# Layer norm centred in the weights, and its rows split after the transpose instead of before

## The diff under test

The mean is no longer subtracted from the rows. At the start PE multiplies the weights of keys, queries, values and up-projection by the matrix I - 1/64 (in two blocks of 64), and the split into parts takes these products. Variance is the mean of squares less the square of the mean, and ACT squares the rows of h themselves. The rows times the inverse root go to PE unsplit, two tiles side by side (tile s and tile s + 4), so that four fp32 transposes fill one bank: channels of the first half of the group in partitions 0 to 63, of the second in 64 to 127. ACT copies the high part out, DVE subtracts it from the bank into the low part. Products have 64 rows: high by high, low weights by high rows, high weights by low rows, each once for either half. The transposes and the split of the second norm move from the head of the expert network's iteration to the end of the iteration before it, into bank 3 between `weights_ch` and `conv_tok`. The up-projection runs by parts of the hidden layer, the first ahead of the scores.

```diff
     2: [("retrieved", 2), ("down_bias", 3), ("conv", 0)],
-    3: [("retrieved_tok", 2), ("weights_ch", 3), ("conv_tok", 0)],
-    4: [("ffn_in0", 3), ("up0", 3), ("up2", 3), ("attn_in0", 1), ("gate", 3), ("hidden0", 1), ("value0", 1),
-        ("phase_k", 1)],
-    5: [("ffn_in1", 3), ("up1", 3), ("up3", 3), ("attn_in1", 1), ("hidden1", 1), ("gate_tok", 3), ("value1", 1),
-        ("phase_q", 1)],
+    3: [("retrieved_tok", 2), ("weights_ch", 3), ("ffn_in", 2), ("conv_tok", 0)],
+    4: [("up0", 3), ("up2", 3), ("attn_in", 1), ("hidden0", 1), ("gate_tok", 3), ("value0", 1), ("phase_k", 1)],
+    5: [("up1", 3), ("up3", 3), ("gate", 3), ("hidden1", 1), ("value1", 1), ("phase_q", 1)],
     6: [("scores0_0", 2), ("scores1_0", 2), ("expert0", 3), ("expert2", 3), ("expert4", 3), ("expert6", 3)],
...
-        neg_mean = {s: sb(f"neg_mean{s}", [P, GT]) for s in (1, 2)}
+        mean_square = {s: sb(f"mean_square{s}", [P, GT]) for s in (1, 2)}
+        square_sums = {s: sb(f"square_sums{s}", [P, GT]) for s in (1, 2)}
         variance = {s: sb(f"variance{s}", [P, GT]) for s in (1, 2)}
         rstd = {s: sb(f"rstd{s}", [P, GT]) for s in (1, 2)}
-        centred = {s: sb(f"centred{s}", [P, GT, D]) for s in (1, 2)}
-        scaled = sb("scaled", [P, GT, D])
-        normed = {s: sb(f"normed{s}", [P, GT, 2, D]) for s in (1, 2)}
-        squares = {s: normed[s][:, :, 0, :] for s in (1, 2)}
-        normed_t = {s: sb(f"normed_t{s}", [P, GT * P], fp32r) for s in (1, 2)}
+        scaled = {s: sb(f"scaled{s}", [P, GT // 2, 2, D]) for s in (1, 2)}
+        squares = {s: scaled[s][:, :, :, :].rearrange("p s h d -> p (s h) d") for s in (1, 2)}
+        normed_hi = {s: sb(f"normed_hi{s}", [P, HALF], fp32r) for s in (1, 2)}
+        normed_lo = {s: sb(f"normed_lo{s}", [P, HALF], fp32r) for s in (1, 2)}
...
+            def normed_high(eng, s, job, i):
+
+                wait_full(eng, job, i)
+                S.activation(normed_hi[s][:, :], bank[BANK_OF[job]][:, :], ACT.Copy).then_inc(normed_hi_ready[s], 1)
+
...
-                    S.activation(squares[s], centred[s][:, :, :], ACT.Square).then_inc(chain_ln[s], 1)
+                def square(s, group, job, j):
+
+                    wait_taken(eng, job, j)
+                    eng.sem_inc(square_begun, 1)
+                    S.activation(squares[s], tiles_of(h_all, group), ACT.Square, scale=D ** -0.5)\
+                        .then_inc(squared[s], 1)
 
...
+                        .then_inc(free[BANK_OF["gate"]], 1)
+                tanh(0)
+                later_windows(3)
                 tanh(1)
-                later_windows(3)
...
                     copy_out(eng, conv_ch[:, :], "conv", i)
+                if attend:
+                    normed_high(eng, 2, "ffn_in", i)
+                if conv and not early(i):
                     copy_residual()
                     if not isinstance(i, int) or i > 0:
-                        square(1, i)
+                        square(1, i, "conv_tok", i)
 
             emit(body)(sc)
...
-                V.tensor_tensor(kq_lo[:, :], kq_raw[:, :], kq_hi[:, :].bitcast(fp32), ALU.subtract)\
+                dve.wait_ge(s_centred, 1)
+                link(V.tensor_copy(kq_hi[:, :], bank[7][:, 0:P]))
+                V.tensor_tensor(kq_lo[:, :], bank[7][:, 0:P], kq_hi[:, :].bitcast(fp32), ALU.subtract)\
                     .then_inc(s_weights_ready, 1)
-                link(V.tensor_copy(v_parts[:, 0:D], v_raw[:, 0:D]))
-                V.tensor_copy(v_parts[:, 2 * D:4 * D], v_raw[:, D:3 * D]).then_inc(s_weights_ready, 1)
-                V.tensor_tensor(v_parts[:, D:2 * D], v_raw[:, 0:D], v_parts[:, 0:D].bitcast(fp32), ALU.subtract)\
+                link(V.tensor_copy(v_hi[:, :], bank[7][:, P:P + D]))
+                V.tensor_tensor(v_lo[:, :], bank[7][:, P:P + D], v_hi[:, :].bitcast(fp32), ALU.subtract)\
                     .then_inc(s_weights_ready, 1)
 
             def split_ffn_weights():
                 dve.wait_ge(s_ffn_loads, 16 * FFN_LOADS)
...
 
-            def norm_centre(eng, s, g):
+            def norm_sums(eng, s, g):
 
                 chain = Chain(eng, chain_ln[s], g, LN_STEPS)
                 h = tiles_of(h_all, g)
                 chain(V.tensor_reduce(sums[s][:, :], h, axis=AX, op=ALU.add))
-                chain(V.tensor_scalar(neg_mean[s][:, :], sums[s][:, :], -1.0 / D, None, ALU.mult))
-                chain(V.tensor_tensor(centred[s][:, :, :], h, over_last(neg_mean[s][:, :], D), ALU.add))
+                chain(V.scalar_tensor_tensor(mean_square[s][:, :], sums[s][:, :], 1.0 / (D * D), sums[s][:, :],
+                                             ALU.mult, ALU.mult))
                 return chain
 
-            def norm_variance(s, chain):
-
-                chain.skip()
-                chain(V.tensor_reduce(sums[s][:, :], squares[s], axis=AX, op=ALU.add))
-                chain(V.tensor_scalar(variance[s][:, :], sums[s][:, :], 1.0 / D, EPS, ALU.mult, ALU.add))
+            def norm_variance(eng, s, g, chain):
+
+                eng.wait_ge(squared[s], g + 1)
+                chain(V.tensor_reduce(square_sums[s][:, :], squares[s], axis=AX, op=ALU.add))
+                chain(V.tensor_tensor(variance[s][:, :], square_sums[s][:, :], mean_square[s][:, :], ALU.subtract))
+                chain(V.tensor_scalar(variance[s][:, :], variance[s][:, :], 0.0, EPS, ALU.max, ALU.add))
 
             def norm_apply(eng, s, g):
 
-                chain = Chain(eng, chain_ln[s], g, LN_STEPS, done=6)
+                chain = Chain(eng, chain_ln[s], g, LN_STEPS, done=5)
                 eng.wait_ge(rstd_ready[s], g + 1)
-                chain(V.tensor_tensor(scaled[:, :, :], centred[s][:, :, :], over_last(rstd[s][:, :], D), ALU.mult))
-                hi, lo = normed[s][:, :, 0, :], normed[s][:, :, 1, :]
-                chain(V.tensor_copy(hi.bitcast(fp32r), scaled[:, :, :]))
-                V.tensor_tensor(lo, scaled[:, :, :], hi, ALU.subtract).then_inc(normed_ready[s], 1)
+                chain(V.tensor_tensor(scaled[s][:, :, :, :].rearrange("p s h d -> p h s d"),
+                                      tiles_of(h_all, g).rearrange("p (h s) d -> p h s d", h=2),
+                                      over_last(rstd[s][:, :], D).rearrange("p (h s) d -> p h s d", h=2), ALU.mult))
                 chain.end()
+
+            def normed_low(eng, s, job, i):
+
+                eng.wait_ge(normed_hi_ready[s], i - (LAG_FEATURES if s == 1 else LAG_ATTEND) + 1)
+                b = BANK_OF[job]
+                V.tensor_tensor(normed_lo[s][:, :], bank[b][:, :], normed_hi[s][:, :].bitcast(fp32), ALU.subtract)\
+                    .then_inc(free[b], 1)
 
             def expert(eng, t, i):
...
 
-                            parts = bank[BANK_OF[job]][:, :].rearrange("p (t a d) -> p t a d", t=4, a=2)
                             four = slice(4 * n, 4 * n + 4)
-                            V.tensor_tensor(value_hi[:, four, :], parts[:, :, 0, :],
+                            V.tensor_tensor(value[:, four, :],
+                                            bank[BANK_OF[job]][:, 0:4 * D].rearrange("p (t d) -> p t d", t=4),
                                             v_b[:, :].unsqueeze(1).broadcast_to([P, 4, D]), ALU.add)\
-                                .then_inc(value_part, 1)
-                            eng.wait_ge(value_part, 2 * (i - LAG_FEATURES) + n + 1)
-                            V.tensor_tensor(value[:, four, :], value_hi[:, four, :], parts[:, :, 1, :], ALU.add)\
                                 .then_inc(free[BANK_OF[job]], 1)
 
                 def act_part(ap, n):
-                    half, part = divmod(n, 2)
+                    part, half = divmod(n, 2)
...
                 if attend:
                     mask_scores(1, 0)
                     mask_scores(1, 1)
-                split_high(0, 1)
+                if features and not early(i):
+                    normed_low(eng, 1, "attn_in", i)
+                split_high(0, 2)
                 split_low(0)
-                split_high(2)
+                split_high(1)
+                split_low(2)
...
+                    normed_low(eng, 2, "ffn_in", i)
                 if features and not early(i):
                     split_features(i - LAG_FEATURES)
+                if attend and conv:
+                    normed_low(eng, 2, "ffn_in", i)
                 if conv:
                     picks(5)
                 if conv and not early(i):
 
                     wait_taken(eng, "conv_tok", i)
                     V.tensor_copy(carried[:, :], minus_half[:, 0:1])
-                    ln = norm_centre(eng, 1, i)
+                    ln = norm_sums(eng, 1, i)
                 picks(6)
                 if conv and not early(i):
-                    norm_variance(1, ln)
...
             last.then_inc(s_setup_pe, 2)
 
-            def token_to_channel(src, job, i):
-
-                half = int(job[-1])
+            def token_to_channel(s, job, g, i):
+
```

(177 more changed lines are left out.)

57 lines of the change are left out of this document (25 added, 32 removed).

## The computation

```python
h = einsum('btkh,ohk->bto', emb[clip(x[..., None] + offsets)], W) + b      # 9 embedding rows per token
n1 = layernorm(h)                                                           # (h - mean) / sqrt(var + 1e-5)
key   = tanh(tanh(n1 @ kw1.T + kb1) @ kw2.T + kb2) * pi                     # query likewise, value = n1 @ vw.T + vb
h = h + (sum_k cumsum(cos key * value) * cos query + sin ...) / sqrt(position * 32)
n2 = layernorm(h)
H = gelu(n2 @ W1 + b1)                                                      # 64 -> 256
probs = softmax(H @ Wg + bg); e = argmax(probs)
out = h + probs[e] * (H @ Wd[e] + bd[e])                                    # one of 8 experts, all 8 computed
```

## Baseline

| | before |
|---|---|
| time, median of 3 runs | 645.74 us (645.12 to 647.32) |
| the profiled execution, its own time | 645.96 us |
| its span in the profile | 644.2 us |
| one iteration of the loop, from one first norm's power to the next (302.09 to 338.28 us) | 36.19 us |
| busy over the span: PE, DVE, ACT, POOL | 565.6, 514.0, 356.4, 426.6 us (88, 80, 55, 66%) |
| busy in 200 to 500 us: PE, DVE, ACT, POOL | 283.4, 261.4, 183.2, 220.3 us |
| TensorE clock granted, mean | 0.98 (1.00 from 100 to 600 us) |

### Profiler output for the unedited kernel

How to read it: one execution, slowest core, us unless ns; L and a number is a source line. 1 busy time by engine, 2 the same in 40 slices (tenths; PEclk the granted TensorE clock), 3 DMA queues, 4 the chain that set the end, 5 groups by cost and what they waited for, 6 DMA issues and landing times.

```text
span 644.2 us, 11075 instructions
## 1 busy us (share of the span) xinstructions
PE 565.6 (88%) x3460; PEld 389.0 (60%) x3460; DVE 514.0 (80%) x1030; ACT 356.4 (55%) x595; POOL 426.6 (66%) x436
## 2 busy tenths in 40 slices
PE   3777789999999989899999989899999989887765
PEld 2445366675757666675757666675757666555543
DVE  3066768797989899797979899797979899797872
ACT  1365676564657566564657566564657565544140
POOL 6553526959687686959587686959587671918356
PEclk9797989999999999999999999999999999999898
DMA  5731313132321403132321403132231400000000
GB/s 143 213 109 53 96 53 97 52 91 73 87 76 36 127 16 98 49 90 73 89 74 37 126 16 103 44 90 73 71 92 39 124 18 1 0 17 1 17 16 17
DMA packets 32889, 43.43 MB, mean 67 GB/s; under 512 B 24422, under 2 KB 24678, under 8 KB 32870
## 3 DMA queue, kind: packets, MB, share of 16 engines
q0 software_dynamic: 10240, 37.76, 20.9%
q1 hardware_dynamic: 22630, 5.43, 3.6%
HBM read 38.98 MB, written 4.19 MB: 67 GB/s over the span
## 4 chain that ended last, share of the span: by engine, by line
POOL 28%; PE 22%; issue 21%; DVE 17%; ACT 10%; DMA 1%; POOLq 1%; DVEq 0%; ACTq 0%
POOL window L420 14%; PE bank L992 6%; POOL add L447 4%; DVE scaled L729 4%; PE bank L962 4%; POOL rstd L436 3%; PE bank L972 3%; POOL add L449 3%; ACT normed_t L494 3%; POOL key_lo L462 2%; DVE normed L732 2%; DVE normed L731 2%; ACT L575 2%; PE bank L946 2%; PE bank L979 2%
## 5 line engine op out<-in xcount | busy, mean ns | idle before, releaser
L420 POOL DMA_INDIRECT window<-in_emb,start x128 | 141.4, 1105 | 42.2 <-issue 40.2
L436 POOL TENSOR_TENSOR rstd<-variance,minus_half 128x8 f32<-128x8 f32 x32 | 54.2, 1692 | 91.7 <-DVE variance L723 91.7
L744 DVE TENSOR_TENSOR picked<-bank,weight 128x512 f32<-128x512 f32 x128 | 85.8, 688 | 33.7 <-PE bank L992 29.9
L992 PE MATMUL bank<-down_hi,act_hi 128*128 128x512 f32 x256 | 108.0, 422 | 3.6 <-DVE picked L744 2.2
L502 ACT ACTIVATE window_t<-bank 128x512 f32<-128x512 f32 (+1 forms) x156 | 87.4, 594 | 41.7 <-PE bank L962 41.5
L962 PE MATMUL bank<-ident,window 128*128 128x128 f32 (+1 forms) x640 | 96.6, 286 | 6.5 <-DMA window<-in_emb,start 3.7
L992 PE MATMUL bank<-down_lo,act_hi 128*128 128x512 f32 x256 | 101.7, 397 | 0.0
L992 PE MATMUL bank<-down_hi,act_lo 128*128 128x512 f32 x256 | 101.7, 397 | 0.0
L447 POOL TENSOR_TENSOR add<-picked 128x512 f32<-128x512 f32 x64 | 89.2, 1393 | 7.9 <-DVE picked L744 7.9
L962 PEld LDWEIGHTS bank<-ident,window 128*128 128x128 f32 (+1 forms) x640 | 77.0, 148 | 20.8 <-DMA window<-in_emb,start 4.2
L972 PE MATMUL bank<-window_t,conv_wt 128*64 128x512 f32 (+1 forms) x320 | 73.9, 608 | 1.5 <-ACT window_t L502 1.5
(11 more groups left out here) (146 smaller groups left out, 1097.9 us busy)
## 6 DMA issues: line engine op xcount, KB each, us to landing
out_h<-result SPq DMA_DIRECT2D x16, 256.0 KB, 2.6
window<-in_emb,start POOLq DMA_INDIRECT x128, 3.9
picked<-in_wd SPq DMA_DIRECT2D x2, 256.0 KB
picked<-in_bd SPq DMA_DIRECT2D x16, 2.0 KB
picked<-in_conv_w SPq DMA_DIRECT2D x1, 144.0 KB
conv_wt<-in_conv_w SPq DMA_DIRECT2D x1, 128.0 KB
picked<-in_w SPq DMA_DIRECT2D x2, 64.0 KB
x_rows<-in_x SPq DMA_DIRECT2D x1, 64.0 KB, 1.8
```

Of the source, the lines that this page charges most:

```text
L420: eng.indirect_dma_start(out=window[:, t, 0:WINDOW], out_offset=None, in_=emb, in_offset=bass.IndirectOffsetOnAxis(ap=start8[:, t:t + 1], ...
L436: G.tensor_tensor(rstd[s][:, :], variance[s][:, :], minus_half[:, :], ALU.pow)\
L744: V.tensor_tensor(picked[:, t, :].rearrange("p (e d) -> p e d", e=EXPERTS), bank[BANK_OF[job]][:, :].rearrange("p (e d) -> p e d", e=EXPERTS),
L992: last = T.matmul(bank[b][:, :], a[:, k, cols], w[:, k, :], start=(k == 0 and n == 0), stop=(k == 1 and n == 2))
```

## Expected

An iteration was DVE's back-to-back stretch plus POOL's 14.7 us, with PE just fitting; 2.2 us less DVE work over fifteen iterations saves 33 us, so 645.7 - 33 is about 613 us, 8 times in 10 between 603 and 628.

## Measured

The edit cost 5.9% of the run time.

| | before | after |
|---|---|---|
| time, median | 645.43 us (643.84 to 647.32) | 683.56 us (681.42 to 686.62) |
| ratio, 95% interval | | 1.059 (1.0554 to 1.0627) |
| the profiled execution, its own time and span | 645.96, 644.2 us | 682.88, 680.9 us |
| busy: PE, DVE, ACT, POOL | 565.6, 514.0, 356.4, 426.6 us | 586.1, 459.6, 345.3, 408.6 us |
| TensorE clock granted, mean | 0.98 | 0.924 |

The change takes 54 us of work off DVE and still costs 38 us. The powers of the first norm on POOL, one for each of the 16 groups, divide a profile into parts: up to the fifth of them, that of the loop's first iteration (the pipeline fills), ten iterations of the loop behind it, and the rest.

The account below looks back on a forecast made before the run.

Parts of the forecast that it names:

- DVE's stretch: Steady loop, first norm's power to the variance: DVE runs back to back, so DVE work removed there shortens the iteration.
- POOL's stretch: Second norm's power to next first norm's power: POOL works without a pause, 14.7 us, and keeps its work.
- 2.2 us less work on DVE: Per iteration: 3.2 us of cast, subtraction, centring and bias additions removed; about 0.75 and 0.2 us added.
- just fits: PE in the loop: some 33 us of work per iteration, with up-projection work filling the wait ahead of the scores.
- The pairs of 64 rows run side by side: PE's 64-row products: double in number, but pairs start every 0.12 us and cost about what the old ones did.
- The rival named in the prediction: 64-row pairs don't overlap: about 2.2 us more PE work per iteration, with shared-bank stall about 662 us; slower overall: 0.05.
- The 33 us of the sum: Whole loop: fifteen iterations, each 2.2 us shorter, save 33 us.
- 0.7 us more for the shared bank: End of an iteration: the path high part, low part, convolution back through that bank grows by about 0.7 us.
- the missing centring: End of an iteration: no longer subtracting the mean gives back the about 0.7 us added on the shared bank's path.
- One microsecond was allowed: Setup, ahead of the loop: it gets about 1 us longer.

## Afterwards

### Why the prediction was wrong

**The main cause.** The kernel became 38 us slower because PE (TensorE) now waits 1.93 us in every iteration, in the middle of its work, for DVE to take the logits out of bank 4. The change put the logits' transposes into the bank that the value products use next, and DVE empties the logits only behind the splits of the activations. With the logits in bank 2, and nothing else changed, the kernel took 642.9 us instead of 683.6: 40.7 us. The change also made the value products one block that needs both of their banks at once; no run tests what that costs by itself.

The stall costs twice. By itself it is worth some 1.4 us an iteration: 36.6 us with eight transposes put behind the stall, in the iterations whose clock stayed up, against 35.2 without the stall. A wait of the same length in the kernel before was worth 1.7. The rest is the clock: behind the stall and the 24 short value products the granted clock falls from 1.00 to 0.51 for 3.4 us and more. Of ten iterations of the loop seven take 38.1 us, three 39.7, where the fall is longer; the mean is 38.6. So stall and clock together cost 3.4 us an iteration (3.1 us against the mean of 35.5 with the logits moved, where the clock fell in two of ten), the change's own gain of 1.0 us goes under, and 2.4 us remain on top of the old 36.2.

**The step that failed.** The prediction said that an iteration is DVE's stretch, from the first norm's power to the second's, and behind it POOL's stretch, that 2.2 us less work on DVE shorten it by as much, and that PE, following with some 33 us of work, "just fits". It had no term for a wait of PE. DVE's stretch became longer, 24.03 us instead of 21.48, with 2.55 us less work of DVE in it. The stretch in the kernel before and in the one after (PE, PEld, DVE, ACT, POOL, clock, DMA share, GB/s):

```profile
302.09:323.57 21.48, 20.58 (x149) 15.13 (x147) 19.96 (x40) 14.38 (x27) 13.50 (x14) 1.00 0.26 67
```

```profile
320.56:344.59 24.03, 21.18 (x163) 15.83 (x164) 17.41 (x38) 14.01 (x26) 12.86 (x14) 0.93 0.23 60
```

What wasn't checked is in what order the jobs now share the banks. The new list of banks was there to read: in bank 4 `gate_tok`, the logits' transposes, stands right ahead of `value0`, where it used to be in bank 5 with window transposes and half the value products ahead of the next job there. In the old iteration DVE took the logits at 314.8 to 315.0 us, after the first value products had begun at 314.36. With the old times and the new order they could only have waited:

```profile
314.36 0.66 PE L1110 MATMUL bank<-v_parts,normed_t 128*128 128x256 f32 x4
```

```profile
314.76 0.28 DVE L841 TENSOR_REDUCE logits<-bank 128x64 f32<-128x128 f32 x1
```

**What was right.** The pairs of 64 rows run side by side: a pair of value products starts every 0.11 us, and 24 of them take 1.4 us. The rival named in the prediction, pairs that don't overlap, was thus the wrong way to slower; that its 662 us lay on the right side was luck. PE's work is near the 33 us forecast: with the logits moved, an iteration without a clock fall is 35.2 us with 1.6 us of waits, so 33.6 us of work. DVE's work fell by 54 us over the span. The 33 us of the sum counted one of the two norms only, and within it the scaling of the rows came out shorter than before, 0.68 us instead of 1.78:

```profile
303.79 1.78 DVE L729 TENSOR_TENSOR scaled<-centred,rstd 128x512 f32<-128x512 f32 x1
```

**The gain was mis-sized, too.** Free of the stall the loop gains 1.0 us per iteration, not 2.2 (35.2 against 36.2). DVE's stretch fell by 0.86 us, from 21.48 to 20.62, and POOL's by 0.15, from 14.71 to 14.56. Within its stretch DVE had 2.7 us less work, more than the 2.2 of the sum, but stood still 1.9 us more. The prediction read this stretch as work back to back; in the kernel before DVE already stood still 1.5 us in it. With the logits moved:

```profile
304.45:325.07 20.62, 19.57 (x163) 14.62 (x164) 17.25 (x38) 13.40 (x26) 12.96 (x13) 1.00 0.25 70
```

PE is busy in 19.6 of these 20.6 us, and in 33.5 of the whole 35.2. The chain of work that ended last runs through another engine than before; its shares in the kernel before, and with the logits moved:

```profile
POOL 28%; PE 22%; issue 21%; DVE 17%; ACT 10%; DMA 1%; POOLq 1%; DVEq 0%; ACTq 0%
```

```profile
PE 73%; ACT 9%; DVE 7%; issue 6%; POOL 3%; DMA 2%; POOLq 0%; ACTq 0%; DVEq 0%
```

So with less work on DVE it is PE that sets the iteration, with 33.6 us of work and 1.6 us of waits. The forecast iteration of 34.0 us left 0.4 us for those waits.

The larger of them stands ahead of the scores, 1.3 us. From the end of the convolution to the start of the scores the kernel before took 7.3 us (330.59 to 337.87), the one with the logits moved 8.2 us (332.19 to 340.38), 0.9 more. On this path DVE waits 2.28 us for the high part, and the square of the mean took 1.27 us where the old small operation took 0.47. It began and ended together with an addition on POOL:

```profile
336.56 1.27 DVE L733 SCALAR_TENSOR_TENSOR mean_square<-sums 128x8 f32<-128x8 f32 x1
```

```profile
336.52 1.29 POOL L455 TENSOR_TENSOR add<-picked 128x512 f32<-128x512 f32 x1
```

In the second norm of the same iteration the same instruction took 0.17 us. The prediction had 0.7 us more for the shared bank here and let the missing centring give it back; up to the scores it didn't. What the loop would gain if the two instructions didn't meet is not tested.

**Setup.** One microsecond was allowed. The centring products stood behind a convolution of 4.5 us on PE, DVE waited 8.8 us for them, and moving them ahead of it took 4.5 us off the time. With both repairs, the logits in bank 2 and the centring products ahead of the convolution, the kernel took 638.6 us, 1.2% below the kernel before. The 613 us forecast stay out of reach, mainly because the gain per iteration was mis-sized.

**What stays open.** Why the clock falls in one iteration and not in the next with the same instructions can't be read from these traces: three of ten kept it with transposes right behind the stall, four of ten with the value products doubled and no stall, eight of ten with the logits moved and nothing else. The Trainium skill ("TensorE: Matmul & The Clock Gate", "What's actually happening") says that the window in which the chip's monitor watches PE's activity runs free and doesn't start anew with the kernel. That the same instructions fare differently agrees with it; no run shows the monitor itself.

### What to carry to other kernels

When a change moves jobs among a few banks, write down for each bank who frees it and where that instruction stands in its engine's order, before and after; a job whose reader is late in the order must not stand ahead of a product that PE meets early. Count a stall of PE in the middle of a full iteration as more than its length where short products stand near it: here a wait of 1.9 us came to 3.4 us. When work leaves the engine that set the pace, ask which one sets it then, and add that engine's waits to its work: here PE had 1.6 us of waits where the forecast left room for 0.4, and over half of the gain forecast went with them. By the code, putting two halves into one block, so that pairs run side by side, makes the block wait for the later of two banks; no run here prices that.

### What the hardware did that wasn't expected

- The granted clock follows more than whether PE is busy. A stall of 1.9 us with products of 256 columns behind it lowered it in two iterations of ten (before with a wait), 24 short products of 64 columns without a stall in none of ten, 48 of them without a stall in six of ten, stall and 24 short products together in ten of ten. In two of the ten iterations of the kernel with the logits moved it fell elsewhere, behind a wait of 1.3 us and the short products of the scores. In the kernel before, with waits of 1.1 us there, it never did between 100 and 600 us.
- With eight window transposes between the stall and the short products it still fell in seven of ten, each time for longer (an iteration of 39.7 us, as three of ten had in after, where the other seven took 38.1). No run separates transposes from other work behind a stall.
- DVE's multiplication of 128 x 512 elements for the scaled rows took 1.78 us before and 0.68 us after in the iterations shown. Before, it began at 303.79, just as an addition on POOL began (303.75); in after it began 1.2 us into such an addition (323.44 against 322.22), and POOL's next one took 1.14 us instead of 0.73. With the logits moved, an operation on 8 elements a row that took 0.17 us elsewhere took 1.27 us beside such an addition and ended with it. What sets this was not tried.
